# Causal attention in a fused four-layer kernel: heads laid in two 64-row halves, one output bank, and ScalarE copies part of the turned weights

### What does this kernel compute?

```python
q, k, v = ...                     # 12 heads x 16; rotary in L2f and L3a
scores = jnp.einsum('bhqd,bhkd->bhqk', q, k) / jnp.sqrt(jnp.float32(HD))
scores = jnp.where(causal[None, None], scores, jnp.finfo(scores.dtype).min)
attn = jax.nn.softmax(scores, axis=-1)
out = jnp.einsum('bhqk,bhkd->bhqd', attn, v)
out = out.transpose(0, 2, 1, 3).reshape(B, S, NQ * HD)
return out @ w_out
```

```python
vals, idx = jax.lax.top_k(probs, TOPK)
gate, up = jnp.split(x2d @ w_gate_up[e], 2, axis=-1)
out = out + combine[:, e:e + 1] * ((jax.nn.silu(gate) * up) @ w_down[e])
```

### What does the change do?

1. In `attend` a *quad* of four heads takes the place of two units: 3 quads a tile, 24 a stage. Heads are laid in two halves of 64 partitions (`HALF_HEADS`), each with four heads in a row block, so Q and K use all 128 partitions. A quad issues four scores products with 64 rows each, alternating between the halves, into two banks. Scores have four banks, turned weights banks 4 and 5, and the weighed outputs only bank 6, for all tiles. The rings of softmax weights and of turned weights grow from 3 to 4 and from 4 to 6. The weighing stands three quads behind. TensorE's weighing of a tile's first quad now waits for `O_out` of the tile before.
2. ScalarE copies the turned weights of the quad's odd unit where `t` = 0, 12 a stage, counted on a semaphore of its own (`act_copied`); VectorE copies the others.
3. The normalising behind the images runs once, after the second image, over its pair's four tiles. The next stage therefore normalises four tiles itself, not two, and `turn_last_image` is gone.
4. `causal_project` computes products of 128 columns and writes 6 slots of Q (ScalarE 4 and VectorE 2), where it wrote 12 heads (8 and 4, without rotary 6 and 6).
5. Loads: SyncE asks in L2f's projection for experts 2 to 15 of `gu` (8064 KB; before 2880 KB of `gu` and the whole `dn` of 4608), in `route` for `dn` (4608 KB; before 6336 of `gu`), in `sort_tokens` for `gu` of experts 0 and 1 and the next weights (1152 and 1056 KB; before 864). In the last layers the same in its sizes.
6. `empty_slots` is cut into 14 pieces, one after each of the first maxima loads.
7. `pe_scores_turned` has 16 fills for 7; `route` has 16 more in the first expert layer.

```diff
@@ attend, TensorE
-                    for hh in range(2):
-                        h = 2 * hp + hh
-                        nc.tensor.matmul(S(s)[:, hh, 0:width(t)], turned_tokens(w.Q[:, h, :], m, t),
-                                         w.K[:, h // 6, m * TOKENS:m * TOKENS + width(t)], start=(hh == 0), stop=False,
-                                         skip_group_check=True)
-                u = s - 4
-                if 0 <= u < U and u % 2 == 1:
...
-                    if hp == 1 and tile >= 2:
-                        pe.wait_ge(O_out, tile - 1)
+            for d in range(D + LAG + 4):
+                if d < D:
+                    m, t, q = quads[d]
+                    if d >= 2:
+                        pe.wait_ge(exp_ready, 2 * d - 2)
+
+
+                    for j in range(2):
+                        slot = 2 * q + j
+                        for half in range(2):
+                            r = span(64 * half, 64)
+                            nc.tensor.matmul(S(2 * d + half)[:, j, 0:width(t)], turned_tokens(w.Q[r, slot, :], m, t),
+                                             w.K[r, slot // 4, m * TOKENS:m * TOKENS + width(t)], start=(j == 0), stop=False,
+                                             skip_group_check=True)
+                e = d - LAG
+                if 0 <= e < D:
+
+                    m, t, q = quads[e]
+                    tile = e // QUADS
+                    wait_copied(pe, 2 * e + 1)
+                    if q == 0 and tile >= 1:
+                        pe.wait_ge(O_out, tile)
...
@@ attend, ScalarE
+                u = 2 * d - 1
+                if 0 <= u < 2 * D and by_scalar(u):
+                    act.wait_ge(turned, u + 1)
+                    if u >= WEIGH_RING:
+                        act.wait_ge(pv_done, (u - WEIGH_RING) // 2 + 1)
+                    nc.scalar.activation(w.PT[:, u % WEIGH_RING, 0:2, :], PTb(u)[:, 0:2, :], ACT.Copy).then_inc(act_copied, 1)
+                tile = ends_tile(d - LAG)
                 if tile is not None:
-                    act.wait_ge(pv_done, (s - 5 + 1) // 2)
+                    act.wait_ge(pv_done, d - LAG + 1)
...
@@ attend, VectorE
-                    if m < IMAGES - 1:
-                        dve.wait_ge(added, m + 1)
+                    if m == PAIR - 1:
+                        dve.wait_ge(added, PAIR)
...
@@ pe_scores_turned
-            fill(nc, self.env, 7, 6)
+            fill(nc, self.env, 16, 6)
@@ causal_project
-    act_heads = [(c, j) for c in range(2) for j in range(6) if (j >= 2 if rope else c == 0)]
-    dve_heads = [(c, j) for c in range(2) for j in range(6) if (c, j) not in act_heads]
+    act_slots = (1, 2, 3, 5) if rope else (0, 1, 2, 3)
+    dve_slots = (0, 4) if rope else (4, 5)
@@ route
-                turn_last_image(nc, env, pe, xn, turned, normed, 3)
+                fill(nc, env, 16, 7)
+                pe.wait_ge(normed, 1)
+                turn_pair(nc, banks, xn, ident, turned, 1, 3)
@@ sort_tokens, SyncE
+            if not w.shared:
+                for dst, src in w.gu_loads:
+                    sp.dma_start(dst, src).then_inc(w.experts_loaded, 16)
```

More of the change, by code:

```diff
@@ L1193, in attend @@
     R, banks, ident = env.R, env.banks, env.ident
-    HP = HEADS // 2
-    units = [(m, t, hp) for m in range(IMAGES) for t in range(2) for hp in range(HP)]
-    U = len(units)
+    quads = [(m, t, q) for m in range(IMAGES) for t in range(2) for q in range(QUADS)]
+    D, LAG = len(quads), WEIGH_LAG
     width = lambda t: (t + 1) * P
@@ L1271, in _ @@
+                tile = ends_tile(d - LAG - 1)
                 if tile is not None:
-                    m, t, _ = units[s - 6]
-                    if s == U + 5:
+                    m = quads[d - LAG - 1][0]
+                    if d >= D:
                         fill(nc, env, 5, 0)
```

330 lines of the change are left out of this document (176 added, 154 removed).

### What did one profiled run look like?

How to read it: one execution, slowest core, us unless ns; L and a number is a source line. 1 busy time by engine, 2 the same in 40 slices (tenths; PEclk the granted TensorE clock), 3 DMA queues, 4 the chain that set the end, 5 groups by cost and what they waited for, 6 DMA issues and landing times. The chain is left out here.

```text
span 1253.4 us, 24963 instructions
## 1 busy us (share of the span) xinstructions
PE 1135.6 (91%) x9437; PEld 802.0 (64%) x9438; DVE 562.5 (45%) x1647; ACT 381.3 (30%) x906; POOL 102.8 (8%) x143
## 2 busy tenths in 40 slices
PE   5998999998998799989998989997899999998994
PEld 2676668666565457745776857775557755756773
DVE  6542254324336347775776112223767742431223
ACT  3232312231513345433552023331245421112221
POOL 2000000000000000000000412221000000050221
PEclk9998998799999799999998989998999999999997
DMA  8029000000000000052005621112500060011112
GB/s 225 2 56 120 1 2 3 1 1 2 2 1 2 1 1 2 2 130 116 2 1 114 170 43 45 49 47 66 161 1 1 2 141 12 1 51 33 50 44 94
DMA packets 42252, 56.37 MB, mean 45 GB/s; under 512 B 16837, under 2 KB 38534, under 8 KB 41130
## 3 DMA queue, kind: packets, MB, share of 16 engines
q1 hardware_dynamic: 31082, 46.49, 15.6%
q0 software_dynamic: 4128, 8.48, 2.1%
q10 hardware_dynamic: 6944, 0.03, 0.3%
HBM read 40.29 MB, written 14.59 MB: 44 GB/s over the span
## 5 line engine op out<-in xcount | busy, mean ns | idle before, releaser
L1997 PE MATMUL banks<-gu,sxT 96*128 x432 | 148.5, 486 | 1.2 <-ACT sxT L2033 1.2
L1315 ACT ACTIVATE work<-banks,nmax 128x128 f32<-128x128 f32 (+1 forms) x288 | 104.9, 417 | 109.4 <-DVE nmax L1345 108.7
L226 PE MATMUL banks<-xT,weights 96*96 96x512 f32 (+3 forms) x256 | 125.7, 637 | 7.1 <-ACT xT L1482 4.4
L193 PE MATMUL banks<-mask,ident 128*128 128x256 bf16 x863 | 108.9, 286 | 19.8 <-PEq L86 10.8
L2061 DVE TENSOR_TENSOR h<-sg,banks 128x384 f32<-128x384 f32 x54 | 29.9, 554 | 211.6 <-ACT sg L2041 211.6
L193 PEld LDWEIGHTS banks<-mask,ident 128*128 128x128 bf16 x863 | 87.2, 103 | 38.2 <-issue 22.4
L1997 PEld LDWEIGHTS banks<-gu,sxT 96*128 96x128 f32 x432 | 77.8, 190 | 44.8 <-issue 1.7
L1345 DVE TENSOR_REDUCE nmax<-banks 128x2 f32<-128x256 f32 (+1 forms) x144 | 80.0, 556 | 56.1 <-PE banks L1257 53.3
L226 PEld LDWEIGHTS banks<-xT,weights 96*96 96x96 f32 (+3 forms) x256 | 45.4, 184 | 65.4 <-issue 59.2
L551 PE MATMUL banks<-Q,K 64*98 64x196 f32 (+2 forms) x960 | 78.5, 304 | 8.8 <-ACT work L705 8.7
L705 ACT ACTIVATE work<-banks 98x1024 f32<-98x1024 f32 (+1 forms) x48 | 49.1, 1023 | 118.0 <-PE banks L551 118.0
(11 more groups left out here) (274 smaller groups left out, 1703.7 us busy)
## 6 DMA issues: line engine op xcount, KB each, us to landing
gu<-in_L2f_gu SPq DMA_DIRECT2D x1, 6336.0 KB, 34.2
xin<-slots SPq DMA_DIRECT2D x54, 96.0 KB, 1.9
dn<-in_L2f_dn SPq DMA_DIRECT2D x1, 4608.0 KB, 27.1
gu<-in_L3f_gu SPq DMA_DIRECT2D x1, 4608.0 KB, 24.6
slots<-zeros SPq DMA_DIRECT2D x1, 2976.0 KB, 16.7
gu<-in_L2f_gu SPq DMA_DIRECT2D x1, 2880.0 KB, 16.2
dn<-in_L3f_dn SPq DMA_DIRECT2D x1, 2592.0 KB, 15.8
slots<-zeros SPq DMA_DIRECT2D x1, 2208.0 KB, 25.2
```

What stands on the lines that cost most here:

```text
L193: nc.tensor.matmul(env.banks[:, bank, first:first + 2 * P], env.ident16[:, :], env.mask16[:, :, :], start=True, stop=True)
L226: ins = nc.tensor.matmul(out, lhs(k, rows), rhs(k, rows), start=(k == 0), stop=(k == 1))
L1315: ins = nc.scalar.activation(w.Pr[:, s % 3, hh, 0:width(t)], S(s)[:, hh, 0:width(t)], ACT.Exp, bias=w.nmax[:, s % 4, hh:hh + 1])
L1997: ins = nc.tensor.matmul(banks[:, 2 + 2 * par + n, 0:EF], w.sxT[:, par, k, :], w.gu[:, bass.ds(e, 1), k, n * EF:(n + 1) * EF].rearrange("p ...
```

### How long did it take before?

| | us |
|---|---|
| median of 3 runs | 1250.95 (1250.03 to 1251.15) |
| the profiled execution, its own time | 1255.26 |
| its span in the profile | 1253.4 |
| TensorE busy | 1135.6 (91% of the span) |
| VectorE busy | 562.5 (45%) |
| ScalarE busy | 381.3 (30%) |
| GpSimd busy | 102.8 (8%) |
| mean granted TensorE clock | 0.957 |

### What did the forecast say?

TensorE's own work was taken to bound attention, VectorE close behind. Terms 3.9 - 8 - 8 - 11 - .6 - 2.2 - 4.6 = -30.5 gave 1220.5 us as a median from 1250.95; range 1208 to 1236.

### Faster or slower?

The kernel now needs 2.9% less time.

The changed kernel takes 1215.34 us as a median of 4 runs (1209.68 to 1219.82), the kernel before 1251.05 beside it (1250.03 to 1256.19). The ratio is 0.9706, 95% interval 0.9665 to 0.9746: faster by 35.7 us, where 30.5 had been forecast; the time lies in the stated range. The profiled execution took 1216.87 with a span of 1215.1, which is 38.3 less span than before. In the experiments' ratios an execution that lies over 1.5% above the fastest of its kernel is left out.

A forecast was written before the change was run, and what follows sets the result against it.

The forecast's parts named there:

- Attention: Three attention stages: -11 us for L2a and -8 for each of the two later ones, by less TensorE work.
- the output bank's wait: In attention, at every second tile end, TensorE's weighing waits 1.0 us for ScalarE's copy out of the only output bank.
- VectorE's near tie: In second-tile attention quads VectorE's 2.74 us nearly equals TensorE's 2.78, so .3 was added to each image.
- Paired scores: Attention scores: row-halved products run in pairs, .86 us a second-tile quad, .44 a first-tile one, plus .20 for mode changes.
- Rivals 2 and 5: Attention scores: short 128-column pairs don't halve, 1233 us, chance .08; or the halves' products don't overlap, 1267, chance .02.
- Rival 1: Attention: VectorE and ScalarE, not TensorE, set the image period at 18 to 18.5; about 1231 to 1236 us, chance .20.
- Rival 4: Attention tile ends: the single output bank makes TensorE wait 1.6 us more at each of 21; 1254 us, chance .04.
- Rival 3: Better than summed: the 1.0 wait vanishes, or added fills shrink the half-clock stretch at 207 to 238; 1204 to 1212, chance .12.
- ScalarE's copies: Twelve turned-weight copies an attention stage, .41 us off VectorE and about .42 onto ScalarE each; costed at nothing outside the output chain.
- Projections: Fewer ScalarE query and key copies remove TensorE's waits: 0 in L2a, -.6 us in L2f, -2.2 in L3a.
- Route and sort: L2f: smaller loads remove the 7.62 us scatter wait, fills then end the sort; -5.0 and +.4 in route, net -4.6 us.
- the pieces of the slot zeroing: Cutting the slot zeroing into pieces changes no wait the trace shows: 0, with 1 us either way.

The follow-up runs named there:

- the second profile: The changed kernel run again with no edit: 1210.8 us over 4 executions, ratio 0.9636 to the kernel before.

### Why was the prediction right, and where it wasn't?

The time lies in the stated range, and the mechanism that carries the forecast, less work for TensorE in attention, is the one measured. That the 38.3 us between the profiles came out only 8 from the sum is also luck: against the sum the convolutional layers are 10.3 better, attention 2.9 and route with sort 1.8, while the experts and L3f's sort are 7.3 worse.

**Attention** carried it. The forecast was -27, the stages gave -29.9. Taken step by step in L2f, by the starts of TensorE's rows:

- A steady image took 17.0 (597.75 to 614.75), forecast 17.1. Its sum is not quite mine. Work is 16.1, not 15.8, the output bank's wait .90 by the starts (.82 in the list), not 1.0, and the .3 added for VectorE's near tie was not needed, as the run with the copy ahead shows (16.1 an image with TensorE never waiting). The tie was no tie: two reduces and two copies take VectorE 2.5 in a second-tile quad by its starts, not 2.74, and it stands for .35 in each, where near zero had been foretold.
- The kernel before was mis-read. I summed 18.5 of work in an image and called the other 1.4 waits. By its starts an image from 602.69 to 622.39 has 19.1 of work and .6 of waits: scores 8.46 and not 7.8 (each unit that precedes a weighing steps .96, not .86), weighing 2.73 and not 3.1, the outputs' turns and projection 2.6 and not 2.4 (2.85 in the changed kernel, where I had them the same). The gain is 3.0 of work against .3 more of waits; I had 2.7 of work and .1 of waits gained. And the 9.5 us of the earlier trace rows count waits of the weight loads beside those of the products: the list of TensorE's own waits has 2.6 us in 4 for that copy from 445 to 660, and .5 in 2 in L3a, a third of what I read.
- By image the gain was 2.9, 1.4, 3.1 and 1.2 (the starts are 587.74, 602.69, 622.39, 642.49 before, and 567.44, 579.44, 597.75, 614.75 after); I had 1.1, 3.0, 3.1 and 1.9, less .3 each. The weighing lags three quads, so the first image's output work and waits fall into the second's time. The total stands: 8.7 for 7.9.
- Paired scores: 1.06 a quad in the second tile and .64 in the first, forecast 1.06 and .64. Rivals 2 and 5 fall, and the pairing stands in every quad. The masks took .23, forecast .32.
- The output bank: 5 waits a stage, .86 on average, 12.9 in all. A steady image has one, as forecast; the second image's 18.3 holds two, against 16.1 with the copy ahead. The chain I named, masks to maxima to exponentials to copy, is the right one, and moving the copy to the front of it took 14.1 us away.
- L2a: -12.6, forecast -11. All of the 3.8 that it had over the others went, not 3.
- Rival 1 (VectorE and ScalarE set the image) fell: TensorE 69.8 busy of 70.2 without the output wait, VectorE 53 to 57. The Trainium skill, "TensorEngine Tiling (Array Packing)", section PSUM Bottleneck, says that after a fourfold speedup of TensorE the copies out of PSUM may become the bottleneck; at this twofold row tiling they did not, and its advice to use both engines gained nothing: with these copies back on VectorE a stage is .4 shorter.
- Rival 4 (slower) named the right bank. Its extra 1.6 at each tile end did not come: the whole wait was .65 to 1.23, at 5 of 7 tile ends.
- Rival 3 (1204 to 1212) came near, 1215.3 and 1210.8, but by neither of its ways: the output bank's wait stood, and the stretch at 207 to 238 is gone in the kernel before with its 7 fills and pieces too (granted clock 1.00 for it in that profile), so it goes without the added fills.

**ScalarE's copies** were put at nothing outside the chain; they cost .3 to .4 a stage, and not in that chain.

**Fills**: +3.9 forecast, 4 x .98 measured.

**Projections**: -.1, -1.2, -1.2, forecast 0, -.6, -2.2. In L2f the turn of the second pair has no wait (the row at 544.16, against 1.47), and VectorE's two tiles more cost nothing. In L3a the 2.20 went too, but the stage gave 1.2 in this profile: it begins with 3.4 us at the lower clock. In the five profiles of the changed kernel's form that have none of it there the stage takes 41.1 in place of 43.2, so the forecast of 2.2 holds.

**Route and sort**: -6.4, forecast -4.6. The wait of 7.62 is gone, and TensorE's fills end the sort, as said. The step that I didn't take was the next one: 3.1 us came back in the experts' stage, since the gap in which the half-clock stretch had passed was gone, so the net is -3.3. The stretch behind the experts is 1.9 longer here (26.1 for 24.2); other profiles of the changed kernel's form have 24.1 to 26.5, so that part moves with the clock, and so do the 2.3 us of L3f's route and sort: its sort takes 33.8 here, begins with 7.4 us at the lower clock, and takes 30.6 in the six other profiles in which it does not.

**The convolutional layers**: -6.4 against +3.9. This is the term that failed. Half clock and one stall are what differs: the kernel before had 45 us at the lower clock there in its profiled execution, 31 of them in a stretch that no other profile repeats, this one has 25, and 20 us less of it are worth up to 10. Part of that is chance (the second profile has 11), but not all, since the averages over the executions differ by 20 us in the whole program as well. The step that failed is the pieces of the slot zeroing, costed at 0 because no wait in the trace hung on them: made alone in the kernel before they gain 5 to 14 us, 2 to 3 of them a stall that the profile puts down to no queue, the rest with less time at the lower clock. I had no term for the clock at all, and no run shows why the pieces change it.

### What carries over to other kernels?

When a buffer that alternated becomes single, walk the chain that frees it and put the freeing instruction ahead of everything on its engine that it does not need; here one moved copy was worth 14 us, half of what the whole re-tiling gave. The bank stayed single and cost nothing more. Sum TensorE's work by the differences of starts, not by busy times: the gaps between differently tiled products belong to the steps. And a gap that is closed may have been hiding a clock stretch, so read the stage behind it too before counting the gain. Compare granted clocks over all executions before a difference of whole times is put down to an edit.

### What did the runs show of the hardware?

- fp32 products on different 64-row halves overlap fully, at 256 and at 128 columns, in whichever order they are issued within four: 1.06 for four of them, in place of 1.72.
- Going from full products into row-halved ones costs .10, and from these to column-grouped ones .10 again (1.06 for .86 of products); the way from full products to column-grouped ones costs .10 in the kernel before.
- GpSimd waits for its scatters while a large load by another queue is in flight: 7.62 and 10.14 us with 6336 and 8640 KB asked for in route, 0 with 4608.
- Around the end of L2f's sort the clock falls to the lower level in all fourteen profiles; whether that stretch falls into the experts' work, for 3 us, is set by the program and not by chance.
- How much time a kernel spends at the lower clock depends on the program too, not only on the execution: 95 us on average in the kernel before, 80 with the slot zeroing in pieces, 75 in the changed one.
